# Flag rows of a graph network kernel held and broadcast as bf16, node flags made once ahead of the message sweep

**Profile.** One profiled execution on the slowest core, in us unless ns is written; L12 is line 12 of the kernel. 1 busy time (PEld: TensorE's weight loads), 2 busy tenths in 40 slices (PEclk: granted clock), 3 DMA queues, 4 the chain that ended last, 5 costly groups with the idle time before them and its releaser, 6 DMA issues. The chain is left out here.

```text
span 5973.9 us, 72134 instructions
## 1 busy us (share of the span) xinstructions
PE 4743.9 (79%) x14238; PEld 2344.1 (39%) x14238; DVE 4047.7 (68%) x8591; ACT 3160.5 (53%) x6373; POOL 2907.1 (49%) x2807
## 2 busy tenths in 40 slices
PE   4999899999959999998677777677775776677675
PEld 1444344444423333433233333233332554444443
DVE  4888588888857777776455666688885444355554
ACT  2777566666636666666455666344443333344443
POOL 4666544444413333332222221455554777677776
PEclk9999899999979999999888999799998555666666
DMA  3878745555435555554656664566665666222221
GB/s 91 173 174 179 148 103 109 113 111 111 102 66 125 123 129 127 119 128 88 152 146 161 161 158 120 137 149 151 155 151 147 194 189 193 72 62 62 62 62 48
DMA packets 1634314, 753.94 MB, mean 126 GB/s; under 512 B 1365925, under 2 KB 1369014, under 8 KB 1633997
## 3 DMA queue, kind: packets, MB, share of 16 engines
q1 hardware_dynamic: 1546366, 625.86, 45.2%
q0 software_dynamic: 87808, 126.63, 8.4%
HBM read 520.15 MB, written 235.15 MB: 126 GB/s over the span
## 5 line engine op out<-in xcount | busy, mean ns | idle before, releaser
L505 POOL DMA_INDIRECT edge_sr<-table,edge_s_idx x784 | 809.5, 1032 | 1116.5 <-DMA edge_s_idx<-src_row 850.1
L533 PE MATMUL bank<-dense__hT,ones 128*128 128x512 f32 x1568 | 876.5, 651 | 116.9 <-ACT dense__hT L1065 114.1
L510 POOL DMA_INDIRECT record<-rank_rec,rank_rank x392 | 419.4, 1070 | 900.1 <-DVE rank_rank L820 794.8
L1065 ACT ACTIVATE dense__hT<-dense__z 128x512 f32<-128x512 f32 x784 | 491.5, 627 | 591.3 <-DVE dense__z L1093 587.6
L1068 ACT ACTIVATE dense__inv<-bank,eps 128x512 f32<-128x512 f32 x784 | 529.8, 680 | 280.0 <-PE bank L533 279.5
L1093 DVE SCALAR_TENSOR_TENSOR dense__z<-bank,centred_col,dense__xc 128x512 f32<-128x512 f32 x588 | 435.5, 741 | 194.8 <-PE bank L533 189.4
L533 PEld LDWEIGHTS bank<-dense__hT,ones 128*128 128x128 f32 x1568 | 289.7, 203 | 523.5 <-ACT dense__hT L1065 364.2
L533 PE MATMUL bank<-dense__xT,w_upd_x 128*128 128x512 f32 x392 | 231.7, 675 | 239.0 <-DVE dense__xT L1084 238.7
L1084 DVE STREAM_TRANSPOSE dense__xT<-dense__xr 128x512 f32<-128x512 f32 x196 | 138.7, 708 | 327.8 <-DMA dense__slot<-slot_of 327.3
L505 POOL DMA_INDIRECT msg_tr<-in_x_dram,msg_t_idx x196 | 189.7, 968 | 323.2 <-DMA msg_t_idx<-dst_gather_idx 272.5
L533 PE MATMUL bank<-dense__xc,w_gcn 128*128 128x512 f32 x392 | 226.5, 662 | 89.7 <-DVE dense__xc L1097 88.2
(11 more groups left out here) (325 smaller groups left out, 11932.6 us busy)
## 6 DMA issues: line engine op xcount, KB each, us to landing
dense__xr<-in_x_dram SPq DMA_DIRECT2D x784, 64.0 KB
dense__slot<-slot_of SPq DMA_DIRECT2D x196, 256.0 KB
edge_tr<-table SPq DMA_DIRECT2D x196, 256.0 KB
edge_mask<-edge_rows SPq DMA_DIRECT2D x196, 256.0 KB
edge_scale<-edge_rows SPq DMA_DIRECT2D x196, 256.0 KB
out_dram<-dense__xr SPq DMA_DIRECT2D x780, 64.0 KB, 2.0
hist_dig<-digit SPq DMA_DIRECT2D x98, 256.0 KB, 3.7
table<-chain_h SPq DMA_DIRECT2D x98, 256.0 KB
```

The source lines that it names most:

```text
L505: pool.indirect_dma_start(out=rows_out, out_offset=None, in_=source, in_offset=bass.IndirectOffsetOnAxis(ap=idx[:, j:j + 1], axis=0)).then ...
L510: pool.indirect_dma_start(out=target, out_offset=bass.IndirectOffsetOnAxis(ap=idx[:, j:j + 1], axis=0), in_=rows_in, in_offset=None, **mor ...
L533: ins = nc.tensor.matmul(target[:], weight[:], xT[:], start=(n == 0), stop=(n == len(terms) - 1))
L1065: ins = nc.scalar.activation(hT[b][:], z[b][:], ACT.Square)
```

**Starting point.**

| stretch (us) | sweep | PE busy | DVE busy | POOL busy | DMA share | xT waits for the slot row: us, times | matmul waits for xT: us, times |
|---|---|---|---|---|---|---|---|
| 0 to 680 | sources | 590.01 | 514.76 | 401.09 | 0.72 | - | - |
| 694 to 1700 | message + dense | 934.00 | 825.00 | 448.42 | 0.50 | 38.8, 41 | 20.6, 3 |
| 1730 to 2830 | edge1 + dense | 989.54 | 829.72 | 404.27 | 0.55 | 96.3, 34 | 61.5, 47 |
| 2850 to 3735 | edge2 + dense | 678.96 | 523.27 | 193.14 | 0.61 | 121.1, 24 | 82.3, 24 |
| 3765 to 4570 | edge3 + dense | 603.24 | 649.77 | 414.50 | 0.62 | 58.5, 32 | 58.3, 26 |
| 4588 to 5130 | edge4 | 368.69 | 240.04 | 411.71 | 0.64 | - | - |
| 5139 to 5974 | attention | 569.08 | 428.52 | 628.72 | 0.23 | - | - |

**Computes.**

```python
x = _layernorm(x + _L0_gnn_ref(...))   # message network: relu(concat(x[src], x[dst], e) @ W1 + b1) @ W2 + b2, summed by dst
x = _layernorm(x + _L1_gnn_ref(...))   # two SAGE convolutions: mean over dst, agg @ W_l + b + h @ W_r
x = _layernorm(x + _L2_gnn_ref(...))   # two GCN convolutions with self loops and edge weights
x = _layernorm(x + _L3_gnn_ref(...))   # batch norm, then attention: softmax over the edges of one src, weighted sum of mapped[dst]
```

**Modification.** The mask of edges becomes a bf16 row of its own (`same_rows`), and so does the mask of the sorted edges for attention. A new block between the source sweep and the message sweep reads all slot numbers once, compares them with zero and writes a bf16 row of flags (`free_rows`); the dense stream loads that row in place of the slot numbers, and "kept" becomes a plain product. Tiles that hold these rows in SBUF become bf16.

```diff
-        edge_rows = dram("edge_rows", [EG, 4, GR])
-        INV, MASK, EW, DIS = range(4)
+        edge_rows = dram("edge_rows", [EG, 3, GR])
+        INV, EW, DIS = range(3)
+
+        same_rows = dram("same_rows", [EG, GR], BF16)
+        free_rows = dram("free_rows", [DG * GR], BF16)
...
-        sorted_mask = dram("sorted_mask", [EP])
+        sorted_mask = dram("sorted_mask", [EP], BF16)
...
+                nc.vector.tensor_copy(mask_b[:], mask[:])
...
-                    sp.dma_start(rank_of[b], slot_of[bass.ds(row, GR), :].rearrange("n a -> (n a)").partition_broadcast(P))\
-                      .then_inc(LD.sem[b], 16)
+                    sp.dma_start(free_of[b][:], free_rows[bass.ds(row, GR)].partition_broadcast(P)).then_inc(LD.sem[b], 16)
...
-                    ins = nc.vector.scalar_tensor_tensor(out=inv[b][:], in0=rank_of[b], scalar=0.0, in1=inv[b][:],
-                                                         op0=ALU.is_lt, op1=ALU.mult)
+                    ins = nc.vector.tensor_tensor(inv[b][:], inv[b][:], free_of[b][:], ALU.mult)
...
-                    sp.dma_start(mask[b][:], row_of_group(MASK)).then_inc(LD.sem[b], 16)
+                    sp.dma_start(mask[b][:], same_rows[bass.ds(k * slots + b, 1), :].rearrange("a c -> (a c)").partition_broadcast(P)).then_inc(LD.sem[b], 16)
...
+        with ExitStack() as part:
+            halves = DG // 2
+            slots_i = part.enter_context(nc.sbuf_tensor("slots_i", [halves, 2, GR], I32))
+            free_b = part.enter_context(nc.sbuf_tensor("free_b", [halves, 2, GR], BF16))
...
+            @block.sync
+            def _(sp):
+                sp.dma_start(slots_i[:], slot_of[0:DG * GR, :].rearrange("(g h c) a -> g h (c a)", h=2, c=GR)).then_inc(slots_in, 16)
+                sp.wait_ge(free_made, 1)
+                sp.dma_start(free_rows.rearrange("(g h c) -> g h c", h=2, c=GR), free_b[:]).then_inc(free_out, 16)
+                sp.wait_ge(free_out, 16)
+
+            @block.vector
+            def _(dve):
+                dve.wait_ge(slots_in, 16)
+                nc.vector.tensor_scalar(free_b[:], slots_i[:], 0.0, None, ALU.is_lt).then_inc(free_made, 1)
+
```

More of the change, by code:

```diff
@@ L390, in build @@
             low_f = tile("low_f")
+            mask_b = tile("mask_b", BF16)
             block = part.enter_context(nc.Block())
@@ L401, in _ @@
                 sp.wait_ge(vectors_ready, 1)
-                for r, t in ((INV, total[0]), (MASK, mask), (EW, weight), (DIS, total[1])):
+                for r, t in ((INV, total[0]), (EW, weight), (DIS, total[1])):
                     sp.dma_start(edge_rows[:, r, :], t[:]).then_inc(vectors_written, 16)
+                sp.dma_start(same_rows, mask_b[:]).then_inc(vectors_written, 16)
                 sp.dma_start(block_view(is_end), end[:]).then_inc(vectors_written, 16)
@@ L980, in dense_stream @@
             slots = len(lanes)
-            xr, xT, xc, hT, z, inv, rank_of = tiles(part, f"dense{start}_", slots, "xr", "xT", "xc", "hT", "z", "inv", "slot")
-            rank_of = [t[:].bitcast(I32) for t in rank_of]
+            xr, xT, xc, hT, z, inv = tiles(part, f"dense{start}_", slots, "xr", "xT", "xc", "hT", "z", "inv")
+            free_of, = tiles(part, f"dense{start}_", slots, "free", dt=BF16)
             PE = Steps(lanes, "pe_done", ["upd_h", "xc", "upd_o", "var0", "mix", "var1", "sage_h", "sage_o", "var2",
@@ L987, in dense_stream @@
             DV = Steps(lanes, "dve_done", ["xT", "z0", "y0", "z1", "x1", "z2", "x2", "z3", "kept", "x4", "out", "x3"])
-            LD = Steps(lanes, "loaded", [f"x{q}" for q in range(QUARTERS)] + ["slot"], 16)
+            LD = Steps(lanes, "loaded", [f"x{q}" for q in range(QUARTERS)] + ["free"], 16)
             ST = Steps(lanes, "stored", [f"out{q}" for q in range(QUARTERS)], 16)
@@ L1128, in message_stream @@
             slots = len(lanes)
-            sr, tr, er, sT, tT, eT, agg, xb, mask = tiles(part, "msg", slots, "sr", "tr", "er", "sT", "tT", "eT", "agg",
-                                                          "xb", "mask")
+            sr, tr, er, sT, tT, eT, agg, xb = tiles(part, "msg", slots, "sr", "tr", "er", "sT", "tT", "eT", "agg", "xb")
+            mask, = tiles(part, "msg", slots, "mask", dt=BF16)
             t_idx, = tiles(part, "msg", slots, "t_idx", shape=(J,), dt=I32)
@@ L1161, in sp_part @@
                         sp.dma_start(er[b][:], dram_rows(edge_attr, row)).then_inc(LD.sem[b], 16)
-                    sp.dma_start(mask[b][:], edge_rows[bass.ds(k * slots + b, 1), MASK, :]
+                    sp.dma_start(mask[b][:], same_rows[bass.ds(k * slots + b, 1), :]
                                  .rearrange("a c -> (a c)").partition_broadcast(P)).then_inc(LD.sem[b], 16)
@@ L1268, in edge_stream @@
             yT, y = (sr, tr) if hidden else (None, v)
-            mask, scale = tiles(part, name, slots, "mask", "scale")
+            scale, = tiles(part, name, slots, "scale")
+            mask, = tiles(part, name, slots, "mask", dt=BF16)
             weight = tiles(part, name, slots, "weight")[0] if gcn else None
@@ L1483, in attention_stream @@
             slots = len(lanes)
-            sr, dr, mask, xns, xnd, t1, t2, num, den = tiles(part, "att", slots, "sr", "dr", "mask", "xns", "xnd", "t1", "t2",
-                                                             "num", "den")
+            sr, dr, xns, xnd, t1, t2, num, den = tiles(part, "att", slots, "sr", "dr", "xns", "xnd", "t1", "t2", "num", "den")
+            mask, = tiles(part, "att", slots, "mask", dt=BF16)
             s_idx, d_idx, o_idx = tiles(part, "att", slots, "s_idx", "d_idx", "o_idx", shape=(J,), dt=I32)
@@ L1638, in build @@
                   slot_of_stream(part, lanes[others]), hist_stream(part, lanes[others], 0, LO_CHUNKS))
+        with ExitStack() as part:
+            halves = DG // 2
+            slots_i = part.enter_context(nc.sbuf_tensor("slots_i", [halves, 2, GR], I32))
+            free_b = part.enter_context(nc.sbuf_tensor("free_b", [halves, 2, GR], BF16))
+            slots_in, free_made, free_out = (sem(n) for n in ("all_slots_in", "free_made", "free_out"))
+            block = part.enter_context(nc.Block())
+            assert DG % 2 == 0 and halves <= P
+            @block.sync
[8 more added lines that the diff above has]
+                nc.vector.tensor_scalar(free_b[:], slots_i[:], 0.0, None, ALU.is_lt).then_inc(free_made, 1)
         dense_shares = (52, 68, 39, DG - 159)
@@ L1727, in build @@
                                                           ("src_s", "prev_s", "next_s", "row_s", "end_s", "out_s"))
-            mask, end, tmp, tmp2 = (tile(n) for n in ("mask_s", "end_flag_s", "tmp_s", "tmp2_s"))
+            end, tmp, tmp2 = (tile(n) for n in ("end_flag_s", "tmp_s", "tmp2_s"))
+            mask = tile("mask_s", BF16)
             in4, out4, fields, around, done4 = (sem(n) for n in ("rec2_in", "sorted_out", "fields", "around", "sorted_done"))
```

**Estimate beforehand.** The prediction took transposes waiting for the slot row, the last load of a dense group, as what narrower rows relieve in edge1 to edge3: 5966.5 - 35 + 10, about 5942 us, range 5905 to 5982.

**Outcome.** Faster: a run takes 1.2% less time than it did.

The changed kernel took 5893.86 us (median of 4 runs, 5891.53 to 5901.0) against 5967.69 us for the kernel before (5961.31 to 5981.95 over 4 runs): 73.8 us less, a ratio of 0.9875 (95% interval 0.9855 to 0.9895).

The account below looks back on a forecast made before the run.

Parts of the forecast that it names:

- No arithmetic gets cheaper: VectorE: "kept" takes 681 ns as int32 compare and product, 683 ns as plain product; scans with bf16 masks keep their time.
- Each halved row lands about 0.55 us sooner: Dense groups of edge1 to edge3: rows shrink from 256 to 128 KB; 90 transpose waits lose 50 to 100 us.
- the late issue: Rest of each transpose wait: the row is issued late, behind SyncE's other waits; predicted to stay, no size given.
- Engines refill part of the gap with other lanes: Waits of edge1 to edge3: other lanes fill part of the gap, so 50 to 100 us become about 35 us.
- nothing is won there: Message sweep: TensorE is busy for 934 of 1006 us and hardly waits for the transpose, so no gain.
- a like block: New block between two sweeps: the block before edge2 takes 8.7 us; with twice the elements, 10 us of cost.
- Edge4 and attention gain nothing: Edge4 and attention sweeps: paced by GpSimd's gathers and scatters, so no gain.
- The strongest way to the other side: Dense loads: issue order and small packets alone set the waits; only the block's cost is left, 5977 us; no separate chance.

**Why the prediction was wrong.**

The main cause of the measured 73.8 us: fewer bytes in SyncE's queue let the last load of each dense group land sooner, and the transposes that wait for it, and hold up the other engines, wait 76.8 us less (327.3 to 250.5 us in the profiles). That it is the bytes is shown by the changed kernel with all flag rows in fp32 again: 1.0027 of the time of the kernel before, with the waits back at 311.8 us. Both kinds of rows carry it, by about half each: the edge masks alone as bf16 gave 0.9922, and the node flags, worked out from the changed kernel with only its masks in fp32 (0.9951) and with all rows in fp32 (1.0027), another 0.76%.

- "No arithmetic gets cheaper": right; the product took 682 ns after 681 ns, the scan 1279 ns after 1277 ns. The Trainium skill, page "VectorE: DVE Perf Modes", section "What auto-detection actually checks", has the packed 16-bit mode taken only where every tensor is 16 bits wide; the two pairs of durations agree, since here one operand of three is.
- "Each halved row lands about 0.55 us sooner, and the waits of edge1 to edge3 shrink by 50 to 100 us": right, at the lower edge. They shrank by 52.4 us (19.2 + 17.3 + 15.9 us), 0.58 us for each of the 90 waits. That the wait for a row is worth about what the queues' rate said is borne out by the kernel before with the int32 row awaited only at the step that uses it: 123.6 us faster by the medians (111 us by the ratio), 0.8 to 0.9 us for each of the 132 waits, inside the 70 to 140 us reckoned from 1.1 us a row. The prediction reckoned with the transfer alone and let the late issue stay; yet the issue of the row on SyncE's queue also got shorter, from a median of 1177 ns to 642 ns, and it followed the mask rows more than the row itself: 761 ns with the masks alone in bf16 and the row still in int32, 985 ns with only the node flags in bf16, 1045 ns with all rows in fp32. What holds an issue up was not traced.
- "Engines refill part of the gap with other lanes, so about 35 us at the end": this term was mis-sized, and it failed. The three sweeps became 68.3 us shorter (27.7 + 26.9 + 13.7 us), all that their waits lost and 16 us more. No refill shows. The lanes' turns are fixed in each engine's program, so an engine that waits for one lane does not go on with another. What came on top lies in edge1 and edge2 alone, 8.5 and 9.6 us beyond their waits, and there the same matmuls were busy for 12.3 and 13.1 us less, with a mean granted clock of 0.98 after 0.97 and 0.91 after 0.90. In the message sweep and edge3 they were busy for 1.8 and 0.2 us less, and these sweeps became no more than their waits shorter. In the kernel before, a pair of matmuls right behind a wait of 27.1 us took 2.08 us, at a granted clock of 0.50, where 1.02 us is usual. So shorter waits may also have kept the clock up; no run tested that by itself.
- "In the message sweep TensorE is busy for 934 of 1006 us and hardly waits for the transpose, so nothing is won there": this step failed, by 23.2 us (14.8 us against the changed kernel with all rows in fp32). The table before had VectorE's own wait for the row (38.8 us in 41 waits, about 0.7 us each once the 10 us of the start are taken off); the prediction dismissed it because TensorE did not wait for that transpose. After the change 14.3 us in 6 waits are left, and the sweep is shorter by about as much as the wait: 23.2 and 24.5 us. The busy share hid that TensorE was held up at another place: its idle time before the message product, put down to ScalarE, went from 40.7 to 22.2 us while its busy time stayed (934.34 and 932.51 us). The kernel before with the int32 row awaited late goes the same way: 12.9 us of these waits, 10.3 us of that idle time, TensorE busy for 933.77 us and the sweep at 984.7 us, from 1017.6 us. Each step of the detour (late transpose, later VectorE steps, later ScalarE step, TensorE) was not traced singly; that the wait and the sweep fell together is what is measured.
- The new block was put at 10 us from the 8.7 us of a like block, "with twice the elements": about right, but the working was not. The new block has four times the elements of the like one (98x1024 against 49x512), not twice, and still took only 8.0 us from its first load to the next sweep's, less than the like one. The message sweep began 7.7 us later. Across the profiles that start varies by some us (687.8 to 694.1 us in three without the block, 695.6 to 701.8 us in five with it). The form of the change as a whole measured 16 us (6 to 26 us by its interval); the traces do not settle where the rest went, if there is any.
- "Edge4 and attention gain nothing": right, +0.6 and +2.5 us.
- The strongest way to the other side, that the issue order and the small packets ahead of the row alone set the waits, is refuted: the changed kernel issues the same loads in the same order with its rows in fp32 and in bf16, and took 1.0027 and 0.9875 of the time of the kernel before.

In numbers: the prediction took 35 us of gain and 10 us of cost where 91.5 us and 7.7 us were measured in the stages. Of the missing 57 us, 23 are the message sweep and 33 the three edge sweeps: 17 that were taken off for a refill that did not come, and 16 beyond their waits.

**What to carry to other kernels.**

Where engines take the steps of several streams in a fixed order, a wait at the head of one stream can be a wait of the whole sweep. Add up the idle time in front of that step and take what the change saves of it in full, even if the busiest engine is listed as waiting for something else: here 76.8 us off such waits came with 73.8 us off the time, and another 8 us paid for the new block. A broadcast row costs its bytes once for every partition in the queue that feeds the step, so a flag in a narrower type pays though no instruction gets faster. And a load that only a late step uses should not stand in the semaphore of an early one: that alone, on the kernel before, was worth 123.6 us by the medians (111 us by the ratio), more than the whole change.

**What the runs showed of the hardware that was not expected.**

- A row of one-byte flags goes into an fp32 product on VectorE at the same price (681 ns, against 682 ns with bf16), and halving the row again, to 512 bytes per partition, went on paying: the kernel's ratio went from 0.9875 to 0.9830, and the queues' busy share fell from 42.6% to 41.5%. The Trainium skill, page "DMA: Bandwidth & Descriptors", section "Specifications", puts the least transfer for full rate at 512 B; no run here went below that with a flag row or measured the rate of one, so the figure itself is not tested here.
- The gain of narrower rows does not saturate everywhere at once. In the message sweep either kind of row alone gave most of it (999.3 us with the masks alone in bf16, 999.5 us with the node flags alone and the block, 994.4 us with both, from 1017.6 us), while in edge3 node flags at a quarter of the old size took the sweep from 818.8 to 798.0 us, more than the 13.7 us that the whole change had given there. These are stages of one profiled execution each.
- An instruction that issues a DMA on SyncE's queue has no fixed length. The same 256 KB int32 row was issued in a median of 1177 ns, and in 761 ns once only the mask rows in the same queue were halved.
